# The first and the last batch tile of a recommendation tower in another order, and its weights loaded in descriptors of 1 KB

## The chip, the cores and the metric

One core of a Trainium2 chip runs the whole program, one launch, float32 in and out. The metric is the device time of one execution in microseconds, smaller is better. The engines are TensorE (PE in the rows, its weight loads PEld), VectorE (DVE), ScalarE (ACT), GpSimd (POOL) and SyncE (SP). Sixteen DMA engines serve all queues.

## What is computed

For each of 2048 samples, 27 embedding rows of 128 numbers are looked up in 27 tables. All pairwise products of the 27 rows are formed, put behind the rows and 16 dense inputs, and run through three layers.

```python
e = jnp.stack([tbl_0[ids[:, 0]], ..., tbl_26[ids[:, 26]]], axis=1)      # 2048 x 27 x 128
inter = jnp.einsum('bfd,bgd->bfg', e, e)[:, TRIU_I, TRIU_J]             # 351 products
h = jnp.concatenate([e.reshape(2048, -1), inter, dense_ctx], axis=1)    # 3823 columns
h = jnp.maximum(h @ W_top1 + b_top1, 0.0)                               # 3823 x 512
h = jnp.maximum(h @ W_top2 + b_top2, 0.0)                               # 512 x 256
y = h @ W_top3                                                          # 256 x 1
```

## The kernel before

The batch is cut into 16 tiles of 128 samples. The programs of all engines are unrolled over the tiles by over_unrolled (line 98), in the order in which each engine's step writes them; nothing is scheduled by the compiler, and semaphores tie the engines together. In step n an engine works on tile n and, beside it, finishes tile n - 1 (called prev).

**The rows.** GpSimd fetches the rows of a tile with one indirect DMA for each feature (line 351), 26 or 25 for a tile, in seven chunks, six of four features and a last one of two (SIZES, line 30). There is one buffer for a tile's rows: chunk q of the next tile is fetched when TensorE has transposed chunk q of this one (line 349). Two small tables are not gathered: for PICKED features VectorE builds one-hot columns out of the pick ids (make_hot, line 483), and TensorE multiplies them with the table held in SBUF (pick_rows, line 663). For pairs of tiles listed in SECOND both tables go that way, elsewhere only one. In the tiles of SIDE_TILES (line 58) one more feature, number 24, is fetched by SP, row by row with 128 small DMAs (fetch_side_rows, line 307), so that GpSimd has one gather less. Its buffers are two, so tile 13's rows wait for tile 9.

**A chunk.** TensorE transposes it into a PSUM bank (transpose_rows, line 641), ScalarE rounds it (embedding_hi, line 391), VectorE takes the remainder (embedding_lo, line 528) and copies the raw values into embT (embedding_raw, line 513). Then TensorE multiplies it with the weights in three passes, high by high, high by low and low by high (multiply_rows, line 691): three matmuls of 128x512 for each feature. There are two PSUM banks for chunks, so chunk q + 2 is transposed when chunk q has been read.

**The products.** When all of a tile is in embT, products (line 712) multiplies it with itself, a tiny matmul for each sample, in four bursts of 64 matmuls by the trace. Bursts 0 and 1 stand in the tile's own step (line 823), 2 and 3 in the next (lines 815 and 817). VectorE turns them round and packs them (products_by_sample, line 536; extras, line 547), TensorE transposes them (transpose_extras, line 731) and multiplies them (multiply_extras, line 745), ScalarE applies the first relu (relu1, line 411), TensorE transposes its result (transpose_h1, line 760), ScalarE and VectorE split it (h1_hi, line 418; h1_lo, line 566), and second_layer (line 767) waits for that split and multiplies it. last_layers (line 572) ends the sample. In the last tile the two chunks that end it are interleaved with its products by last_chunks (line 785); then a step without a tile runs the rest, serially.

**The weights.** SP loads them in 16 pairs of blocks of 512 KB, each partition's 4 KB in one piece (load_weights, line 285); from the fourth on a load waits until ScalarE has rounded the pair four places before it (W_AHEAD, line 63). ScalarE and VectorE split each pair during the first tile, in turn with the chunks (line 444), the last two pairs in the second. SP's queue also takes the first ids (line 296), which GpSimd waits for, the other ids, one of the two pick tables after the eighth pair (TABLE_AFTER, lines 62 and 300), and behind the weights b2, w3, the dense inputs, the second table and the side ids. The first pick ids are loaded by ScalarE before its first work (line 431), later ones when the earlier have been used (line 374).

Of the kernel before, what the change touches and what calls it, by code (L numbers as in the profile page):

```python
# [56 lines left out]

SIDE_TILES = [3, 5, 7, 9, 11, 13]
SIDE = PICKED_AT - 1
SIDE_BUFFERS = 2  # L60
SIDE_IDS_AT_ONCE = 16
TABLE_AFTER = 7
W_AHEAD = 4
BLOCK32 = 32

# [94 lines left out]
def build(nc, ids, pick_ids, side_ids, dense, tables, picked_tables, weights, b2, w3, out):  # L160
    with ExitStack() as ctx:
# [122 lines left out]
        def _(sp):  # L284
            def load_weights(j):
                if j >= W_AHEAD:

                    sp.wait_ge(w_hi_ready, j - W_AHEAD + 1)
                sp.dma_start(w_raw[:, 2 * j:2 * j + 2, :], weights[j].rearrange("p (k n) -> p k n", k=2)
                             ).then_inc(w_loaded[j], 16)  # L290

            def load_table(k):
# [5 lines left out]
            for j in range(W_PAIRS):  # L298
                load_weights(j)
                if j == TABLE_AFTER:  # L300
                    load_table(1)
            sp.dma_start(b2_sb[:, :], b2.partition_broadcast(P)).then_inc(small_loaded, 16)
# [57 lines left out]
        def _(act):  # L360
# [10 lines left out]
            def load_pick_ids(pair, k):  # L371
                if pair >= 1:

                    act.wait_ge(hot_ready, hots_before(pair) * HOT_BLOCKS)
                act.dma_start(pick_ids_sb[k][:, :], pick_ids[k, pair].partition_broadcast(P)
                              ).then_inc(pick_ids_loaded[k], 16)
# [47 lines left out]
            def step(tile, prev, n):  # L424
# [5 lines left out]
                if n == 0:  # L430
                    load_pick_ids(0, 1)
                    split_weights(0)
                    split_weights(1)
                for q in range(NQ):
                    if prev is not None and q == NQ - 1:
                        h1_hi(prev, n)
                    embedding_hi(tile, q)
                    if prev is not None and q == 4:
                        extras_hi(prev, n)
                    if prev is not None and q == 5:  # L440
                        relu1(prev, n)
                    if picks_taken_after(tile, q):
                        pick_halves_hi(tile.pair)
                    if n == 0:
                        for j in weights_after(q):
                            split_weights(j)
                        if q == 2:
                            split_table(1)
                    for j in late_weights_after(n, q):
                        split_weights(j)  # L450
                    if n == 2 and q == 3:
                        split_table(0)
                    if q == NQ - 1 and tile.t + 1 < TILES and (tile.t == 0 or tile.parity == 1):

                        pair = tile.pair + 1 if tile.t == 0 else tile.pair + 2
                        if pair < TILES // 2:
                            for k in picked_in(pair):
                                load_pick_ids(pair, k)
# [4 lines left out]
        def _(dve):  # L463
# [121 lines left out]
            def step(tile, prev, n):  # L585
# [8 lines left out]
                if n == 0:  # L594
                    split_weights(0)
                    split_weights(1)
                for q in range(NQ - 1):
                    if prev is not None and q == 3:
                        products_by_sample(prev, n)
# [24 lines left out]
                if picks_taken_after(tile, q):  # L624
                    pick_raw(tile)
                if prev is not None:
                    h1_lo(prev, n)
# [10 lines left out]
        def _(pe):  # L638
# [146 lines left out]
            def last_chunks(tile, prev, n):  # L785

                multiply_rows(tile, NQ - 2, end=1)
                products(tile, 0)
                products(tile, 1)
                second_layer(prev, n)  # L790
                products(tile, 2)
                products(tile, 3)
                multiply_rows(tile, NQ - 2, first=1)
                multiply_rows(tile, NQ - 1)

            def step(tile, prev, n):
# [6 lines left out]
                if prev is None:  # L803
                    transpose_rows(tile, 0)
                    transpose_rows(tile, 1)
                following = tile_of(n + 1)
                for q in range(NQ if n < TILES - 1 else NQ - 2):
                    multiply_rows(tile, q)
                    for pair, k, part, count in hots_in(tile, q):
                        pick_rows(pair, k, part, count)  # L810
                    if q == NQ - 1:
                        multiply_picks(tile)
                    if prev is not None:
# [4 lines left out]
                        if q == 3:  # L818
                            multiply_extras(prev, n)
                        if q == 5:  # L820
                            second_layer(prev, n)
                    if q >= NQ - 2:
                        products(tile, q - (NQ - 2))
                        transpose_rows(following, q - (NQ - 2))
                    else:
                        if n == TILES - 1 and q == NQ - 3:

                            multiply_picks(tile)
                        transpose_rows(tile, q + 2)
# [4 lines left out]
                if n == TILES - 1:  # L834
                    last_chunks(tile, prev, n)

            over_unrolled(pe, step)


# [44 lines left out]
```

## Time and profile before

| | us |
|---|---|
| three runs, median | 540.9 |
| three runs, lowest and highest | 538.77 to 541.46 |
| profiled execution, its own time | 537.51 |
| profiled execution, span | 535.9 |
| TensorE busy in the span | 504.4 (94%) |
| GpSimd busy in the span | 381.7 (71%) |
| VectorE busy | 264.1 (49%) |
| ScalarE busy | 120.5 (22%) |

The span runs from the first to the last instruction of the core; some 1.6 us of the execution's own time lie outside it. Times in the rows are counted from the span's start. Busy shares are means over stages that have different limits: the first tile is filled with the loading and splitting of weights, the middle repeats one tile's work, and the end is a chain of small steps. A GpSimd that is 71% busy is not a GpSimd with 29% to spare, since the time in which it issues a DMA doesn't count as busy. What an engine waited for is in the waits, and where it counted is in the chain of work that ended last.

### The profile page before, as it was taken

What the parts mean: (1) busy time and instruction counts of PE and PEld (TensorE: products, weight loads), DVE (VectorE), ACT (ScalarE), POOL (GpSimd) and SP (SyncE); (2) the same over time, 40 slices, a digit from 0 to 9 for tenths busy, and PEclk for the clock granted to TensorE, in tenths of its full rate; (3) what the DMA queues carried; (4) which work ended last, traced back from release to release, by engine and by line L of the source; (5) the groups of instructions that cost most, each with busy time, mean ns of one, the idle gap of its engine ahead of it and who ended that gap; (6) DMA issues with size and microseconds to landing.
All of it is one profiled execution on the core that took longest, in us unless ns stands there. A gap on an engine that the chain in (4) does not pass through costs nothing.

```text
span 535.9 us, 16901 instructions
## 1 busy us (share of the span) xinstructions
PE 504.4 (94%) x6440; PEld 414.2 (77%) x6440; DVE 264.1 (49%) x524; ACT 120.5 (22%) x215; POOL 381.7 (71%) x409
## 2 busy tenths in 40 slices
PE   0688999999999999999999999999999999999985
PEld 0566887778878888888888888788887888888874
DVE  2686644546354463536535452544636265354431
ACT  3894221211112111111211111121112112111111
POOL 5777777777777777777777777777777777777700
PEclk9999999999999999999999999999999999999999
DMA  7786232222222222222222223222232222222100
GB/s 265 234 263 196 54 76 56 53 57 57 62 58 56 53 56 77 56 54 57 56 63 57 57 54 74 57 56 54 57 76 54 56 57 53 53 55 57 51 7 2
DMA packets 19676, 39.47 MB, mean 74 GB/s; under 512 B 8038, under 2 KB 10860, under 8 KB 19596
## 3 DMA queue, kind: packets, MB, share of 16 engines
q0 software_dynamic: 12864, 26.37, 18.7%
q1 hardware_dynamic: 5004, 10.45, 5.9%
q10 hardware_dynamic: 1728, 1.57, 1.6%
q8 instruction: 51, 0.84, 0.7%
q14 instruction: 29, 0.24, 0.2%
HBM read 38.36 MB, written 0.01 MB: 72 GB/s over the span
## 4 chain that ended last, share of the span: by engine, by line
PE 81%; POOL 11%; issue 4%; DMA 3%; ACT 0%; DVE 0%; POOLq 0%; DVEq 0%
PE acc L657 18%; PE acc L661 18%; PE acc L658 18%; POOL rows L351 11%; PE trans L653 9%; PE gram L726 8%; DMA rows<-table,ids_sb 2%; PE picks L675 2%; PE picks L676 2%; PE misc L657 1%; PE misc L764 1%; PE misc L661 1%; PE misc L658 1%; PE misc L742 1%; DMA ids_sb<-ids 1%
## 5 line engine op out<-in xcount | busy, mean ns | idle before, releaser
L351 POOL DMA_INDIRECT rows<-table,ids_sb x402 | 380.9, 948 | 125.8 <-issue 120.4
L657 PE MATMUL acc<-w_hi,emb_hi 128*128 128x512 f32 x408 | 172.4, 423 | 0.0
L533 DVE TENSOR_TENSOR emb_lo<-trans,emb_hi 128x512 fp32r<-128x512 f32 (+2 forms) x112 | 71.8, 641 | 188.4 <-ACT emb_hi L402 188.4
L658 PE MATMUL acc<-w_lo,emb_hi 128*128 128x512 f32 x408 | 161.9, 397 | 2.0 <-issue 2.0
L661 PE MATMUL acc<-w_hi,emb_lo 128*128 128x512 f32 x408 | 162.3, 398 | 0.0
L402 ACT CAST emb_hi<-trans 128x512 fp32r<-128x512 f32 (+2 forms) x112 | 61.5, 550 | 338.7 <-PE trans L653 331.4
L661 PEld LDWEIGHTS acc<-w_hi,emb_lo 128*128 128x128 f32 x408 | 77.3, 189 | 19.1
L658 PEld LDWEIGHTS acc<-w_lo,emb_hi 128*128 128x128 f32 x408 | 77.9, 191 | 16.1 <-issue 2.4
L653 PE MATMUL trans<-ident,rows 128*128 128x128 f32 x402 | 66.6, 286 | 23.5 <-DMA rows<-table,ids_sb 22.9
L657 PEld LDWEIGHTS acc<-w_hi,emb_hi 128*128 128x128 f32 x408 | 77.7, 190 | 13.5
L524 DVE COPY embT<-trans 128x512 f32<-128x512 f32 (+2 forms) x112 | 72.6, 648 | 12.5 <-PE trans L653 12.5
L653 PEld LDWEIGHTS trans<-ident,rows 128*128 128x128 f32 x402 | 45.3, 142 | 32.1 <-issue 14.0
L726 PEld LDWEIGHTS gram<-embT 128*27 128x27 f32 x4096 | 44.6, 104 | 21.0 <-issue 16.1
L726 PE MATMUL gram<-embT 128*27 128x27 f32 x4096 | 53.5, 192 | 1.1 <-issue 0.4
L544 DVE STREAM_TRANSPOSE prod<-gram 128x864 f32<-128x864 f32 x16 | 31.2, 1949 | 20.9 <-PE gram L726 20.9
L495 DVE TENSOR_SCALAR hot<-pick_ids_sb,row_number 128x256 fp32r<-128x256 int32 x96 | 30.9, 377 | 10.9 <-PE picks L676 10.9
L675 PE MATMUL picks<-hot,table_hi 128*128 128x256 f32 x96 | 24.2, 282 | 0.0
L676 PE MATMUL picks<-hot,table_lo 128*128 128x256 f32 x96 | 24.2, 280 | 0.0
L657 PE MATMUL acc<-w_hi,second_hi 128*128 128x512 f32 x48 | 18.9, 395 | 0.6 <-ACT second_hi L409 0.6
L676 PEld LDWEIGHTS picks<-hot,table_lo 128*128 128x128 f32 x96 | 18.1, 188 | 1.4
L675 PEld LDWEIGHTS picks<-hot,table_hi 128*128 128x128 f32 x96 | 18.0, 188 | 1.4
L658 PE MATMUL acc<-w_lo,second_hi 128*128 128x512 f32 x48 | 19.1, 397 | 0.0
(63 smaller groups left out, 341.3 us busy)
## 6 DMA issues: line engine op xcount, KB each, us to landing
side_rows<-table SPq DMA_DIRECT2D x768, 0.5 KB
w_raw<-weights SPq DMA_DIRECT2D x16, 512.0 KB, 4.9
rows<-table,ids_sb POOLq DMA_INDIRECT x402
pick_ids_sb<-pick_ids ACTq DMA_DIRECT2D x12, 128.0 KB, 3.6
table_raw<-picked SPq DMA_DIRECT2D x2, 512.0 KB, 6.9
ids_sb<-ids SPq DMA_DIRECT2D x1, 195.0 KB, 4.1
b_sb<-b SPq DMA_DIRECT2D x1, 128.0 KB, 5.5
w_sb<-w SPq DMA_DIRECT2D x1, 128.0 KB, 6.6
```

Source lines behind the costliest of these rows:

```text
L351: nc.gpsimd.indirect_dma_start(rows[:, f, :], None, tables[f], bass.IndirectOffsetOnAxis(ap=ids_sb[:, tile.t * GATHERS + f:tile.t * GATHER ...
L402: nc.scalar.copy(emb_hi[b][:, :width], trans[b][:, :width]).then_inc(hi_ready, 1)
L524: nc.vector.tensor_copy(embT[tile.parity][:, :, features[0]:features[0] + count], trans[b][:, :count * P].rearrange("d (f s) -> d s f", f= ...
L533: nc.vector.tensor_tensor(emb_lo[b][:, :width], trans[b][:, :width], emb_hi[b][:, :width].bitcast(F32), ALU.subtract).then_inc(lo_ready, 1)
L544: nc.vector.transpose(prod[:, :].rearrange("p (f g) -> p g f", g=FEATURES), gram[:, :, 0:FEATURES].rearrange("p s g -> p g s")).then_inc(p ...
L653: last = nc.tensor.transpose(trans[tile.bank(q)][:, a * P:(a + 1) * P], of, ident[:, :])
L657: nc.tensor.matmul(into, hi, weight_hi, start=first, stop=False)
L658: nc.tensor.matmul(into, hi, weight_lo, start=False, stop=False)
L661: return nc.tensor.matmul(into, lo, weight_hi, start=False, stop=final)
L675: nc.tensor.matmul(into, table_hi[k][:, row, :], hot[count % 2][:, b, :], start=row == 0, stop=False)
L676: last = nc.tensor.matmul(into, table_lo[k][:, row, :], hot[count % 2][:, b, :], start=False, stop=row == ROW_BLOCKS - 1)
L726: last = nc.tensor.matmul(gram[BLOCK32 * c:BLOCK32 * c + FEATURES, s, 0:FEATURES], e, e, start=True, stop=True)
```

## The change

- A tile more, 15, gets its feature 24 from SP's row DMAs, so GpSimd issues one gather less, and SP 128 row DMAs more.
- Each load of weights is written as four pieces of 1 KB for each partition; the array in DRAM is laid out anew on the host so that the pieces are (c p) rows. What lands where in SBUF is the same.
- The first pick ids are loaded on SP's queue, after the eighth pair of weights and just ahead of the table, no longer by ScalarE at the start.
- Tile 0: TensorE transposes chunk 5 after the multiplication of chunk 4 and no longer after that of chunk 3.
- Tiles 1 to 14: TensorE's order stays; the code of the last two chunks is only written out.
- Tile 15: the multiplication of chunk 3 and what follows it move into last_chunks. h1 of tile 14 is transposed right after the multiplication of chunk 4, then chunks 5 and 6, then the second layer of tile 14 runs; then one feature of chunk 5 and one burst of products alternate four times; chunk 6 and the picks come last. ScalarE does relu1 and h1_hi of tile 14 in chunk 4's turn and VectorE h1_lo ahead of chunk 5, to match.

```diff
-SIDE_TILES = [3, 5, 7, 9, 11, 13]
+SIDE_TILES = [3, 5, 7, 9, 11, 13, 15]
+PIECES = 4
...
-                sp.dma_start(w_raw[:, 2 * j:2 * j + 2, :], weights[j].rearrange("p (k n) -> p k n", k=2)
+                sp.dma_start(w_raw[:, 2 * j:2 * j + 2, :].rearrange("p k (c n) -> p (k c) n", c=PIECES // 2),
+                             weights[j].rearrange("(c p) n -> p c n", c=PIECES)
                              ).then_inc(w_loaded[j], 16)
+            def load_first_pick_ids():
+                sp.dma_start(pick_ids_sb[1][:, :], pick_ids[1, 0].partition_broadcast(P)).then_inc(pick_ids_loaded[1], 16)
...
                 if j == TABLE_AFTER:
+                    load_first_pick_ids()
                     load_table(1)
...   (ScalarE)
-                    load_pick_ids(0, 1)
+                last_tile = n == TILES - 1
                 for q in range(NQ):
-                    if prev is not None and q == NQ - 1:
+                    if prev is not None and q == NQ - 1 and not last_tile:
                         h1_hi(prev, n)
                     embedding_hi(tile, q)
                     if prev is not None and q == 4:
                         extras_hi(prev, n)
-                    if prev is not None and q == 5:
+                        if last_tile:
+                            relu1(prev, n)
+                            h1_hi(prev, n)
+                    if prev is not None and q == 5 and not last_tile:
                         relu1(prev, n)
...   (VectorE)
+                    if last_tile and q == NQ - 2:
+                        h1_lo(prev, n)
...
-                if prev is not None:
+                if prev is not None and not last_tile:
                     h1_lo(prev, n)
...   (TensorE)
             def last_chunks(tile, prev, n):
-                multiply_rows(tile, NQ - 2, end=1)
-                products(tile, 0)
-                products(tile, 1)
+                multiply_rows(tile, NQ - 4)
+                multiply_extras(prev, n)
+                multiply_rows(tile, NQ - 3)
+                transpose_h1(prev, n)
+                transpose_rows(tile, NQ - 2)
+                transpose_rows(tile, NQ - 1)
                 second_layer(prev, n)
-                products(tile, 2)
-                products(tile, 3)
-                multiply_rows(tile, NQ - 2, first=1)
+                for burst in range(BURSTS):
+                    multiply_rows(tile, NQ - 2, first=burst, end=burst + 1)
+                    products(tile, burst)
                 multiply_rows(tile, NQ - 1)
+                multiply_picks(tile)
...   (TensorE, step)
-                for q in range(NQ if n < TILES - 1 else NQ - 2):
+                for q in range(NQ - 2 if n < TILES - 1 else NQ - 4):
                     multiply_rows(tile, q)
-                    for pair, k, part, count in hots_in(tile, q):
+                    hots = hots_in(tile, q)
+                    if n == 0 and q == NQ - 3:
+                        transpose_rows(tile, NQ - 2)
+                    for pair, k, part, count in hots:
                         pick_rows(pair, k, part, count)
...
+                    if n > 0 or q != NQ - 4:
                         transpose_rows(tile, q + 2)
...   (host)
-                                  ).reshape(W_PAIRS, 2, P, H1).transpose(0, 2, 1, 3).reshape(W_PAIRS, P, 2 * H1),
+                                  ).reshape(W_PAIRS, 2, P, PIECES // 2, 2 * H1 // PIECES).transpose(0, 1, 3, 2, 4
+                                            ).reshape(W_PAIRS, PIECES * P, 2 * H1 // PIECES),
```

## Rows read from the trace of the kernel before

**Rows 1.** Busy time by stage: window, sum, each engine, PE clock, DMA share, GB/s
```profile
0.00:36.00 36.00, 17.56 (x68) 13.67 (x69) 19.34 (x33) 25.46 (x39) 24.32 (x32) 0.95 0.78 253
...
500.00:536.00 36.00, 28.58 (x449) 22.73 (x447) 13.18 (x26) 5.07 (x10) 6.53 (x7) 1.00 0.07 17
```

**Rows 2.** TensorE's waits (total us, times, longest): whole span, then 62 to 140
```profile
PE trans L653 <- DMA rows<-table,ids_sb: 22.9, 10, 13.5
...
PE trans L653 <- DMA rows<-table,ids_sb: 1.3, 3, 0.6
```

**Rows 3.** Chain of work that ended last, in order of time: start, us, what
```profile
41.78 7.37 DMA rows<-table,ids_sb
...
127.04 2.46 DMA rows<-table,ids_sb
...
129.54 0.65 PE trans L653 x4
```

**Rows 4.** GpSimd's gathers: costliest groups (busy, mean ns, idle before), and its waits
```profile
L351 POOL DMA_INDIRECT rows<-table,ids_sb x402 | 380.9, 948 | 125.8 <-issue 120.4
...
POOL rows L351 <- PE trans L653: 1.8, 6, 0.3
```

**Rows 5.** DMA issues: size and median us from issue to landing
```profile
ids_sb<-ids SPq DMA_DIRECT2D x1, 13.0 KB, 4.1
...
out<-y SPq DMA_DIRECT2D x1, 8.0 KB, 1.5
```

**Rows 6.** DMA queues from 2.5 to 3.0 us: packets, MB, share of 16 engines
```profile
q10 hardware_dynamic: 38, 0.03, 33.2%
q1 hardware_dynamic: 34, 0.01, 21.5%
```

**Rows 7.** Timeline of the first tile: start, us, engine, line, operation, [idle before]
```profile
5.15 1.10 POOL L351 DMA_INDIRECT rows<-table,ids_sb  x1 [3.57 <-DMA ids_sb<-ids]
...
17.11 1.11 ACT L368 CAST gram<-w_raw 128x512 fp32r<-128x512 f32 x2
...
29.36 1.05 ACT L380 CAST table_hi<-table_raw 128x1024 fp32r<-128x1024 f32 x1
...
38.98 0.66 PE L653 MATMUL trans<-ident,rows 128*128 128x128 f32 x4 [1.24 <-DMA rows<-table,ids_sb]
...
45.21 0.60 ACT L368 CAST misc<-w_raw 128x512 fp32r<-128x512 f32 x1
...
49.19 0.66 PE L653 MATMUL trans<-ident,rows 128*128 128x128 f32 x4 [1.93 <-DMA rows<-table,ids_sb]
```

**Rows 8.** SP's DMA queue, from 8.0 to 8.5 us and from 44.5 to 45.0
```profile
q1 hardware_dynamic: 56, 0.20, 100.0%
...
q1 hardware_dynamic: 83, 0.08, 70.1%
```

**Rows 9.** Timeline of the last tile
```profile
510.06 0.60 PE L653 MATMUL trans<-ident,rows 128*128 128x128 f32 x4
...
514.79 0.60 PE L764 MATMUL misc<-ident,prod 128*128 128x128 f32 x4
...
516.04 0.69 DVE L569 TENSOR_TENSOR second_lo<-misc,second_hi 128x512 fp32r<-128x512 f32 x1 [0.64 <-ACT second_hi L422]
...
519.40 1.26 PE L726 MATMUL gram<-embT 128*27 128x27 f32 x127 [0.36 <-issue]
...
520.58 0.49 PE L657 MATMUL acc<-w_hi,emb_hi 128*128 128x512 f32 x1
520.71 1.86 DVE L544 STREAM_TRANSPOSE prod<-gram 128x864 f32<-128x864 f32 x1 [0.88 <-PE gram L726]
...
523.12 0.49 PE L658 MATMUL acc<-w_lo,emb_hi 128*128 128x512 f32 x1 [2.05 <-issue]
...
525.79 0.49 PE L742 MATMUL misc<-ident,extra 128*128 128x128 f32 x3
```

**Rows 10.** DMA queue of 16 KB packets, whole span
```profile
q8 instruction: 51, 0.84, 0.7%
```

## What I predict, and how

> **What bounds the kernel now.** I read the stages first, then the waits, then the chain, then the two ends. The windows show TensorE idle for 18.4 us of the first 36 us and for 7.4 us of the last 36 us [rows 1]; of the 31.5 us that it is idle in all (535.9 - 504.4) that leaves 5.7 us for everything between. The waits say why: TensorE waits for gathered rows, 22.9 us in ten waits, of which only 1.3 us in three waits fall between 62 and 140 us [rows 2]; the other seven, 21.6 us, come before 62 us, and none after 140. Those three small waits decide most. The chain shows the last of them: the gather issued at 127.04 us lands 2.46 us later, and the transpose starts at 129.54 [rows 3]. Behind it stands GpSimd, which issues one gather per 0.948 us plus 0.30 us, 402 times, and is never held back: its six waits for TensorE cost 1.8 us in all, 0.3 us each, the usual gap [rows 4]. So up to 129.5 us the pace is GpSimd's clockwork, begun when the ids landed (first gather at 5.15 us after 3.57 us of waiting for them [rows 7]); from there to about 510 us it is TensorE's own work; at the end a serial tail. A saving in the first tile that doesn't move GpSimd's start is given back at the later gather waits, the last at 129.5 us.
>
> **Sum.** Base: this execution took 537.51 us, its span 535.9 us. The three runs shown have the median 540.9 us (538.77 to 541.46); I add the change to that.
>
> **Pick ids off the start.** In the kernel before, ScalarE's queue loads 128 KB of pick ids at the very start, together with the 13 KB of first ids, which land 4.1 us after issue; the small store of the output lands in 1.5 us [rows 5]. Between 2.5 and 3.0 us the pick ids' queue took 33.2% of the DMA engines' time and the ids' queue 21.5% [rows 6]. Together 55%, so the engines were not full, and the ids lost something, but not half their rate. Bounds: nothing, and 4.1 - 1.5 = 2.6 us. I take 0.4 us, near the lower end by the unfilled engines: GpSimd starts at about 4.75 us and everything up to 129.5 us moves by **-0.4 us**, if TensorE gains at least as much in the first tile (next part). On SP the ids now go ahead of table 1 and of weight pairs 8 and on. That adds one issue of about 0.4 us and 128 packets near 20 us, by 70 ns each (38 packets in 33.2% of 16 engines for 0.5 us [rows 6]) 0.6 us of the 16 engines. ScalarE splits the table only at 29.36 us [rows 7], and pair 8 behind it, some 9 us after the table's issue: hidden. If that cover were gone it would cost about 1 us of ScalarE's chain, still under GpSimd's pace.
>
> **1 KB descriptors.** The same 8.4 MB in four times the packets. A 4 KB packet cost 143 ns of an engine (56 packets fill 100% of 16 engines for 0.5 us), a 1 KB packet in the stretch of b2 and w3 68 ns (83 take 70.1%) [rows 8]. For a row of 1 KB in the weights the bounds are 36 ns (a quarter of 143) and 68 ns; so a pair of 512 packets takes 1.14 to 2.2 us of all 16 engines. I take 50 ns, 1.6 us. With gathers taking about a fifth of the engines, that is 2.0 us a pair (2.7 us at 68 ns). ScalarE needs about 2.1 us for each pair (two copies in 1.11 us [rows 7], a third over as many elements), and 0.6 us for the half of each chunk, so 2.4 us a pair. The weights thus arrive at about the pace at which they are used. What is to be gained: the gather issued at 41.78 us landed 7.37 us later, against 2.46 us in the quiet stretch [rows 3], and TensorE waited 1.93 us for it at 49.19 us [rows 7]. If the finer packets let a gather through in 3 to 5 us, TensorE is 2 us earlier there. It can't keep that: at 129.5 us the gather comes when GpSimd has issued it. **0 us** on the end, 0.4 us kept through the term above.
>
> The Trainium skill (DMA: Bandwidth & Descriptors, Why small descriptors are slow) gives a fixed overhead of about 3 beats a packet of 32-byte beats; it speaks against the split: by it 4 x 35 beats instead of 131 would make a pair 7% longer, 1.22 us by my estimate, and the sum would be the same. The measured 68 ns for 1 KB is far more than that, so the row's price is my bound.
>
> **First tile on TensorE.** The transposes of chunk 5 (line 829 with q = 3) move behind the multiplication of chunk 4. They waited 1.24 us for their gathers at 38.98 us [rows 7]; now twelve matmuls of 0.23 us run in that time. What is late next is the split of chunk 5 on ScalarE and VectorE, which starts after them; picks of about 1 us cover part of it. Worth -0.3 to -1.2 us inside the first tile, given back as above: **0 us**.
>
> **Side row of tile 15.** One gather less (1.25 us of GpSimd near 507 us), where no PE wait for a gather is left: 0 us. SP issues 128 more row DMAs at about 0.5 us each, some 60 us after those of tile 13, done by about 495 us, before they are read: 0 us. If late, TensorE would wait at the transposes of chunk 6.
>
> **Last tile.** Up to the end of multiply_extras(14), at 510.06 us [rows 9], both orders do the same. Before: transposes of 5, multiplication of 4, picks, h1's transposes at 514.79, then 128 gram matmuls, the second layer, 128 more up to 520.6, and a stop of 2.05 us ahead of 523.12, put down to issue; extras are transposed at 525.79 [rows 9]. After, step by step:
> - multiply 4: eleven such matmuls lie between 523.12 and 525.79, 0.24 us each and 0.23 but for the first [rows 9]; so 12 x 0.23 = 2.8 us, to 512.9, h1's transposes and those of 5 and 6 to 513.9.
> - second_layer(14) waits for second_lo. From h1's transposes to the end of that subtraction the trace has 516.04 + 0.69 - 514.79 = 1.94 us [rows 9], so it starts at 514.9: a **new wait of 1.0 us** where the grams stood before. ScalarE and VectorE have the split of chunk 5 queued behind h1's; it is ready by 515.6, ahead of the second layer's end at 516.5.
> - four times one feature of chunk 5 and one burst: three matmuls about 0.9 us with the changes between shapes (an estimate: 3 x 0.23 and 0.1 at either side), a burst of 64 grams 0.62 us (half of 127 in 1.26 us [rows 9]). Without a stop the grams end at 522.6.
> - VectorE's transpose starts right behind the last gram and takes 1.86 us [rows 9]; with about 0.6 us for the copies (an estimate), extras can be transposed 2.45 us after a last gram. Chunk 6 and picks, 9 x 0.23 = 2.1 us, fit into this. So 525.1 without a stop: **-0.7 us**.
>
> **The stop.** TensorE's instructions seem to come by a queue of their own, 51 packets of 0.84 MB in all, 16 KB each [rows 10]. Over 6440 matmuls with a weight load each that is 65 bytes an instruction, so a packet holds about 128 matmuls. In the tail two stops lie just so far apart: 0.36 us ahead of 519.40, with one of 128 grams done, and 2.05 us, exactly 127 grams and one matmul later [rows 9]. The second block took 523.12 - 519.40 = 3.7 us, though it was used up in 1.4 us. In the new order 67 matmuls take 1.5 us, 128 take 2.1 to 2.9 us: still faster than 3.7 us. Counting matmuls from the common point (before: 171 to the first stop), block edges fall at 43, 171 and 299 of the new order, the grams run from 37 to 301: one edge just inside the first burst, one at the third's start, one two matmuls before the grams end. The first block is there by about 520.4 (stop 0.1 to 0.5 us), the next 3.8 us later, 524.2, so the grams end at about 524.2 and extras are transposed at 526.4 to 526.8, against 525.79: **+0.8 us**. The bounds are -0.7 (no stop) and +1.5 (each block 0.3 us later and the first stop whole).
>
> Together -0.4 + 0 + 0 + 0.8 = +0.4 us: 541.3 us.
>
> **Rivals.**
> 1. *No stop in the tail.* The mixed bursts give the fetch its time: -0.4 - 0.7 = -1.1 us, 539.8 us. For it: 67 matmuls in 1.5 us is little over half the old density. Against it: 3.7 us a block. Chance 0.2. The Trainium skill (Runtime: NRT & Kernel Launch, Instruction fetch mechanics) has blocks of 256 instructions, a buffer of 2048 for TensorE and a fetch that is mostly hidden; by that this rival would hold. The trace agrees on the block, but its stop of 2.05 us after some 270 matmuls speaks against so deep a buffer.
> 2. *Slower: weights too late.* If a 1 KB packet costs over about 72 ns of an engine, a pair takes over 2.9 us beside the gathers, and the fourteenth, which ScalarE splits at 45.2 us now, lands later than that [rows 7]. From there each ns costs 14 x 512 / 16 / 0.8 = 0.56 us of the first tile, of which TensorE's waits of 1.3 us before 130 us absorb some. At 80 ns: 8 x 0.56 - 1.3 = +3.2 us, 0.4 more with the tail, 544.5 us. Against: 68 ns measured. For it: the 70 ns of the pick ids are near that point. Chance 0.12.
> 3. *Faster: the ids land as a lone small DMA.* 2 us earlier and no stop: -2.7 us, 538.2 us. Against: the half-empty engines. Chance 0.08.
> 4. *The split does nothing* (packets stay at 4 KB): TensorE's waits in the first tile remain, GpSimd's pace stays, +0.4 us as forecast. It shares the forecast's time; its chance is in it.
>
> **How the numbers follow.** Forecast 0.60 (with rival 4), rival 1 0.20, rival 2 0.12, rival 3 0.08. Outside rivals 2 and 3 the unknown terms reach from -1.1 to +1.5 us around the median; the runs of before alone spread from 538.8 to 541.5. 538.0 to 543.5 holds the forecast, rival 1 and half of the two ends. A measurement of this kernel tells about 0.5%, 2.7 us, from no change: faster 0.07 (most of rival 3), slower 0.11 (most of rival 2), same 0.82.
>
> **What would show it.** First gather at 4.5 to 5.0 us and the first tiles' gathers moved by as much; w_raw in 1 KB packets; the wait at 49 us smaller, the last of the later ones, at 129 us, larger; a wait of about 1 us ahead of the second layer near 514 us; a stop inside or right after the last burst. I am wrong if GpSimd starts over 1 us earlier, if ScalarE waits for weights after 15 us, or if the grams run without a stop.

## The result, and the profile after

Fourteen runs of each kernel side by side: 536.74 us (534.46 to 538.16) after, 539.68 us (536.65 to 541.46) before. The ratio is 0.9948, interval 0.993 to 0.9966: 2.8 us faster, where I had forecast 541.3 us and no change. 536.74 lies below the range. Of the 4.6 us between forecast and measurement 1.2 lie in the base: I counted from 540.9 us, the median of three runs, and fourteen give 539.68.

The profiled execution of after took 536.86 us (span 535.1), that of before 537.51 us, 2.2 us under its kernel's median. So the two traces side by side show only part of the gain, and I read them by place.

Busy time by stage of after (columns as in [rows 1]; the second stretch is one microsecond shorter than there):

```profile
0.00:36.00 36.00, 18.07 (x65) 14.16 (x66) 20.35 (x36) 25.27 (x38) 26.17 (x33) 0.91 0.85 260
...
500.00:535.00 35.00, 29.14 (x447) 22.62 (x446) 13.08 (x26) 5.16 (x10) 5.20 (x6) 1.00 0.05 14
```

GpSimd is busy 26.17 us of the first 36 against 24.32, since it starts earlier; TensorE works only 0.5 to 0.6 us more in either stretch. The start, first as a timeline row of GpSimd, then as the DMA issue of the first ids (size, median us to landing), then SP's queue from 1.5 to 2.0 us (packets, MB, share of 16 engines), and last, of the kernel before, the pick ids' queue (q10) and SP's (q1) from 2.0 to 2.5 us:

```profile
2.87 1.10 POOL L358 DMA_INDIRECT rows<-table,ids_sb  x1 [1.29 <-DMA ids_sb<-ids]
```

```profile
ids_sb<-ids SPq DMA_DIRECT2D x1, 13.0 KB, 1.8
```

```profile
q1 hardware_dynamic: 118, 0.01, 18.1%
```

```profile
q10 hardware_dynamic: 33, 0.03, 25.1%
q1 hardware_dynamic: 24, 0.00, 3.9%
```

The ids land in 1.8 us instead of 4.1 [rows 5], and the first gather runs at 2.87 us instead of 5.15 [rows 7]. With nothing beside them the ids move 118 packets in half a microsecond; beside the pick ids it is 24, though the 16 engines are only 29% busy there. A packet of the ids takes no longer: 3.9% of 16 engines for 0.5 us, over 24 packets, is 13 ns, and 18.1% over 118 is 12 ns. This is the largest difference of the two traces.

TensorE's waits for gathers (total us, times, longest), over the span and from 62 to 140 us, the last of them in the timeline, and one piece of the chain of work that ended last:

```profile
PE trans L665 <- DMA rows<-table,ids_sb: 19.5, 7, 11.7
...
PE trans L665 <- DMA rows<-table,ids_sb: 1.6, 4, 0.6
```

```profile
28.14 1.11 PE L665 MATMUL trans<-ident,rows 128*128 128x128 f32 x4 [3.57 <-DMA rows<-table,ids_sb]
...
128.94 0.66 PE L665 MATMUL trans<-ident,rows 128*128 128x128 f32 x4 [0.38 <-DMA rows<-table,ids_sb]
```

```profile
21.75 6.35 DMA rows<-table,ids_sb
```

The small waits up to 129 us are still there, so GpSimd's clockwork sets the time up to the last one, as before [rows 2, 3]. The gather behind the wait at 28.14 us took 6.35 us to land beside 1 KB pieces.

The tail, from the timeline; the first row is where it begins in the kernel before, the others are of after:

```profile
509.36 0.86 PE L661 MATMUL acc<-w_hi,second_lo 128*128 128x512 f32 x3
```

```profile
508.97 0.86 PE L673 MATMUL acc<-w_hi,second_lo 128*128 128x512 f32 x3
...
512.47 0.60 PE L776 MATMUL misc<-ident,prod 128*128 128x128 f32 x4
...
514.47 0.39 PE L669 MATMUL misc<-w_hi,second_hi 128*128 128x256 f32 x1 [0.85 <-DVE second_lo L578]
...
522.34 0.13 PEld L738 LDWEIGHTS gram<-embT 128*27 128x27 f32 x2 [0.22 <-issue]
522.61 1.95 DVE L553 STREAM_TRANSPOSE prod<-gram 128x864 f32<-128x864 f32 x1 [5.26 <-PE gram L738]
...
525.07 0.55 PE L754 MATMUL misc<-ident,extra 128*128 128x128 f32 x3 [0.22 <-DVE extra L567]
```

The second layer waits 0.85 us, and a stop of 0.22 us stands before the last two gram matmuls. As the length of the tail I take the time from the start of the last three matmuls of multiply_extras(14), 508.97 here and 509.36 before, to the transposes of tile 15's extras: 525.07 - 508.97 = 16.10 us, against 525.79 - 509.36 = 16.43 us [rows 9].

### The profile page after: what moved, and what is told of

Read it like the earlier page. It is cut to its first block, busy times and chain, and to the rows that moved or that the text cites. A ratio compares the mean times of both kernels' runs of the same rounds, so it can differ in the third digit from the quotient of the medians.

```text
span 535.1 us, 17293 instructions
## 1 busy us (share of the span) xinstructions
PE 508.0 (95%) x6440; PEld 415.5 (78%) x6440; DVE 263.1 (49%) x524; ACT 120.7 (23%) x215; POOL 382.7 (72%) x408
## 3 DMA queue, kind: packets, MB, share of 16 engines
q10 hardware_dynamic: 1584, 1.44, 1.5%
## 4 chain that ended last, share of the span: by engine, by line
PE 66%; POOL 21%; issue 7%; DMA 3%; ACT 1%; DVE 1%; ACTq 0%; POOLq 0%; DVEq 0%
POOL rows L358 21%; PE acc L669 15%; PE acc L673 15%; PE acc L670 15%; PE trans L665 7%; PE gram L738 7%; DMA rows<-table,ids_sb 2%; PE picks L687 1%; PE picks L688 1%; PE misc L776 1%; PE misc L669 1%; PE misc L673 1%; PE misc L670 1%; PE misc L754 1%; DVE w_lo L484 0%
## 5 line engine op out<-in xcount | busy, mean ns | idle before, releaser
L738 PE MATMUL gram<-embT 128*27 128x27 f32 x4096 | 54.8, 192 | 1.0 <-issue 0.2
L687 PEld LDWEIGHTS picks<-hot,table_hi 128*128 128x128 f32 x96 | 18.1, 189 | 1.7 <-DVE hot L504 0.2
L578 DVE TENSOR_TENSOR second_lo<-misc,second_hi 128x512 fp32r<-128x512 f32 x16 | 11.1, 692 | 16.9 <-ACT second_hi L428 16.7
L688 PEld LDWEIGHTS picks<-hot,table_lo 128*128 128x128 f32 x96 | 18.1, 188 | 1.4
```

Of the source, the lines that this page charges most:

```text
L687: nc.tensor.matmul(into, table_hi[k][:, row, :], hot[count % 2][:, b, :], start=row == 0, stop=False)
L688: last = nc.tensor.matmul(into, table_lo[k][:, row, :], hot[count % 2][:, b, :], start=False, stop=row == ROW_BLOCKS - 1)
L738: last = nc.tensor.matmul(gram[BLOCK32 * c:BLOCK32 * c + FEATURES, s, 0:FEATURES], e, e, start=True, stop=True)
```

## The experiments

Every kernel was run beside the kernel before on one chip; kernels of a group share a chip and the runs of before. In the group of ids_only, pieces_only, last_only and before_again before took 539.43 us, in that of after_whole, after_ids_first, after_dense_first and before_shift 539.46 us, in the last one 538.84 us. The columns below are of the one profiled execution of each.

| kernel | ratio to before (interval) | first gather, us | last gather wait near 130 us, ends at | tail, us |
|---|---|---|---|---|
| before | | 5.15 | 129.54 | 16.43 |
| before_again | 1.0001 (0.9985 to 1.0017) | 5.42 | 131.47 | 15.82 |
| pieces_only | 1.0001 (0.9983 to 1.0018) | 5.75 | 130.65 | 16.96 |
| last_only | 0.9993 (0.9979 to 1.0007) | 5.52 | 131.32 | 16.68 |
| after_ids_first | 1.0001 (0.9988 to 1.0013) | 5.15 | 130.71 | 16.95 |
| ids_only | 0.9958 (0.9939 to 0.9976) | 2.66 | 128.05 | 15.55 |
| after | 0.9948 (0.993 to 0.9966) | 2.87 | 128.94 | 16.10 |
| after_whole | 0.9952 (0.9934 to 0.997) | 2.86 | 128.27 | 16.68 |
| after_dense_first | 0.9962 (0.9947 to 0.9976) | 3.40 | 128.60 | 16.06 |
| distinct_ids | 0.9969 (0.9952 to 0.9985) | 3.38 | 128.57 | 16.19 |
| before_shift | 0.9959 (0.9945 to 0.9974) | 5.17 | 130.14 | 14.09 |
| ids_shift | 0.9921 (0.9894 to 0.9948) | 2.66 | 127.99 | 14.04 |

**Each part alone.** ids_only is before with only the pick ids moved:

```diff
+            def load_first_pick_ids():
+                sp.dma_start(pick_ids_sb[1][:, :], pick_ids[1, 0].partition_broadcast(P)).then_inc(pick_ids_loaded[1], 16)
...
                 if j == TABLE_AFTER:
+                    load_first_pick_ids()
...
-                    load_pick_ids(0, 1)
```

> The kernel before with one edit: the first pick ids are loaded on SP's queue beside the table. Theory A (the start of GpSimd's gathers sets the time up to 130 us): first ids land about 1.8 us after issue and no longer 4.1, the first gather starts at 2.9 us, and the run is 2.0 to 2.5 us faster than before, ratio about 0.996. Theory B (the 1 KB descriptors bring it) and theory C (the last tile brings it): no change, ratio 1.000.

pieces_only is before with the four pieces of the weights alone:

```diff
-                sp.dma_start(w_raw[:, 2 * j:2 * j + 2, :], weights[j].rearrange("p (k n) -> p k n", k=2)
+                sp.dma_start(w_raw[:, 2 * j:2 * j + 2, :].rearrange("p k (c n) -> p (k c) n", c=PIECES // 2),
+                             weights[j].rearrange("(c p) n -> p c n", c=PIECES)
```

> The kernel before with one edit: each load of weights in descriptors of 1 KB. Theory A: the first gather stays at 5.15 us and the run is within 0.7 us of before. Theory B: the gathers of the first tile land sooner and the run is 2 us or more faster. The loads themselves at 52 ns a packet take about 1.7 us of the 16 engines each, against 1.14.

last_only is before with the last tile's order, its side row and the code that goes with them (the parts of the diff under last_tile and last_chunks), without the first tile's reorder:

> The kernel before with the last tile's new order and the side rows of tile 15 alone. Theory A: from the end of the extras' multiplication to the transposes of the next extras 15.4 us and no longer 15.7; the run is 0.2 to 0.7 us faster, ratio 0.999. Theory C: 2 us or more faster.

before_again is the kernel before, unchanged:

> The kernel before, unchanged, to see what two profiles of one kernel differ by and what a ratio of 1 measures as. Expected: ratio 1.000 within 0.2%; GpSimd's first gather again near 5.15 us, and slow gathers (over 1.05 us) at other places than in the first profile; the stop of about 2 us in the last tile again at the same instruction.

ids_only alone has the gain, 2.3 us. The pieces and the last tile can't be told from nothing; last_only missed its expectation, its tail is 16.68 us and not 15.4. The six kernels of the table with an early start have the end of their last gather wait at 127.99 to 128.94 us (mean 128.4); the six without have it at 129.54 to 131.47 us (mean 130.6). So the two and a bit microseconds of the start pass through some 100 gathers to the end of that stage. Before and before_again differ by 1.9 us there though they are the same kernel: one profiled pair couldn't have shown this.

What scatters is GpSimd itself. A few gathers take it longer than 1.03 us, where the others take 0.94. If their excess over 0.94 us is summed up to that wait (0.4 us in before, 2.1 in before_again and in after), then the end of the wait, less the start of the first gather, less this sum, is 123.8 to 124.1 us in all twelve traces of the table. This is the clockwork in numbers. It also says why the profiled pair shows only 0.60 us there (128.94 against 129.54): 1.7 of the 2.28 us went to slow gathers that the first profile of before happened not to have.

One tail of the table can't be compared with the others. In pieces_only TensorE's granted clock is 0.50 (1.2 GHz) from 524.7 to 527.2 us (columns as in [rows 1]), and its 128x512 matmuls start 0.43 us apart and not 0.23; that makes this tail about 1.2 us longer:

```profile
524.70:527.20 2.50, 2.50 (x7) 1.86 (x6) 0.00 (x0) 0.00 (x0) 0.00 (x0) 0.50 0.00 0
```

The part from the other side, after with each of the two gone. after_whole takes the weights whole again (the reverse of the diff of pieces_only); after_ids_first loads the pick ids on ScalarE at the start again (the reverse of that of ids_only):

> The changed kernel with the weights again in one piece of 4 KB for each partition. Theory A (only the early start of the gathers counts): same as the changed kernel, ratio to before 0.995, first gather near 2.9 us. Rival B (the finer descriptors are what lets the early start be used, since the first tile's gathers land sooner): ratio 0.998 or above, with waits for gathers near 48 us of 1 us or more.

> The changed kernel with the first pick ids again on ScalarE's queue at the start; all else as changed. Theory A: first ids land 4 us after issue, first gather at 5.2 to 5.7 us, ratio to before 0.999 to 1.000: the rest of the change is worth nothing that can be measured. Rival B or C: 0.997 or below.

Without the pieces the gain stays; without the move of the pick ids it is gone, with the whole rest of the change in place. The rest is worth nothing that these runs can see.

**Why were the ids slow?** Either any 128 KB on a second queue holds them up, or these 128 KB do: every partition's descriptor reads the same row of DRAM. after_dense_first puts the dense inputs, also 128 KB but 128 different rows, on ScalarE's queue at the start:

```diff
+                    act.dma_start(dense_sb[:, :], dense[:, :]).then_inc(dense_loaded, 16)
...
-            sp.dma_start(dense_sb[:, :], dense[:, :]).then_inc(dense_loaded, 16)
```

> The changed kernel with the dense inputs (128 rows of 1 KB, each from another place, where the pick ids are one row read 128 times) loaded on ScalarE's queue at the start. Theory D (any 128 packets on a second queue hold up the first ids, by sharing what feeds the engines): ids land 3.5 to 4.1 us after issue, ratio to before 0.999 to 1.000. Rival E (it is the reading of one row 128 times that is slow): ids land at 1.8 to 2.3 us, ratio 0.995 to 0.996.

distinct_ids leaves the pick ids in their place and lays them out in DRAM once for each partition:

```diff
-                act.dma_start(pick_ids_sb[k][:, :], pick_ids[k, pair].partition_broadcast(P)
+                act.dma_start(pick_ids_sb[k][:, :], pick_ids[k, pair]
...
-        "pick_ids": ids[:, PICKED].reshape(TILES // 2, PAIR, len(PICKED)).transpose(2, 0, 1),
+        "pick_ids": np.broadcast_to(ids[:, PICKED].reshape(TILES // 2, PAIR, len(PICKED)).transpose(2, 0, 1)[:, :, None],
+                                    (len(PICKED), TILES // 2, P, PAIR)),
```

> The kernel before with one edit: the pick ids lie in DRAM once for every partition, so that each of the 128 descriptors of a load reads a row of its own; the load stays at ScalarE's start. Theory E (reading one row 128 times is what is slow): the first ids land 2.2 to 2.6 us after issue, first gather at 3.2 to 3.6 us, ratio 0.996 to 0.9975, and the pick ids of the middle land in clearly under 3.6 us. Theory D (any 128 KB on a second queue at the start holds them up): first gather at 5.1 to 5.5 us, ratio 0.999 to 1.001.

DMA issues of distinct_ids, then of after_dense_first, then of after_ids_first:

```profile
pick_ids_sb<-pick_ids ACTq DMA_DIRECT2D x12, 128.0 KB, 2.1
...
ids_sb<-ids SPq DMA_DIRECT2D x1, 13.0 KB, 2.4
```

```profile
dense_sb<-dense ACTq DMA_DIRECT2D x1, 128.0 KB, 2.2
...
ids_sb<-ids SPq DMA_DIRECT2D x1, 13.0 KB, 2.4
```

```profile
pick_ids_sb<-pick_ids ACTq DMA_DIRECT2D x12, 128.0 KB, 3.7
...
ids_sb<-ids SPq DMA_DIRECT2D x1, 13.0 KB, 4.1
```

The same bytes in the same place on the same queue: read from one row they land in 3.7 us (the median of the twelve loads of pick ids) and the first ids in 4.1 us; read from 128 rows, 2.1 and 2.4 us. The 2.4 us of after_dense_first lie just above the range of rival E. The ids alone took 1.8. So some 0.6 us of the 2.3 are the price of a second queue, and 1.7 us that of reading one row 128 times. distinct_ids gets 0.9969 with nothing moved at all.

**The tail's stops.** before_shift is before with 64 tiny matmuls at TensorE's start, while it waits for the first rows (each of the 32 calls makes two; they go to a PSUM bank that is written anew before it is read):

```diff
             pe.wait_ge(ident_ready, 1)
+            for _ in range(32):
+                nc.tensor.matmul(picks[:FEATURES, :FEATURES], ident[:, :FEATURES], ident[:, :FEATURES], start=True, stop=True)
```

> The kernel before with 32 small matmuls on TensorE at its start, 64 in the trace's count, about 1 us in which TensorE has nothing to do. Theory F (the stop in the last tile is instruction supply in blocks of 128 matmuls): all block edges move by 64 matmuls, the stop of 2 us behind the last gram goes; one of 0.5 to 1 us comes in the middle of the second run of 128 grams; from the end of the extras' multiplication to the next extras' transposes 14.6 to 15.3 us and no longer 15.6 to 16.4; ratio to before 0.998 to 0.999. Rival G (the stop belongs to the change of shape from grams to 128x512 matmuls, or to the place): 2 us at the same instruction, ratio 1.000.

Timeline of its tail:

```profile
520.60 0.72 PE L728 MATMUL gram<-embT 128*27 128x27 f32 x63 [0.34 <-issue]
521.38 1.95 DVE L544 STREAM_TRANSPOSE prod<-gram 128x864 f32<-128x864 f32 x1 [0.85 <-PE gram L728]
...
524.15 0.49 PE L744 MATMUL misc<-ident,extra 128*128 128x128 f32 x3
```

64 matmuls at 2 us into the kernel move the stop 500 us later by 64 matmuls: it stood behind the products, now it stands 63 before their end. The stop of 2.05 us [rows 9] is gone, the tail is 2.3 us shorter than that of before (1.5 to 2.3 us shorter than the four tails of this order at full clock), and the kernel 2.2 us faster. That TensorE gets its instructions in blocks of 128 matmuls with their weight loads is shown by this, and the places counted from it held. The gain is larger than the expectation had it.

ids_shift joins this to ids_only:

> The kernel before with two edits alone: its first pick ids on SP's queue behind the eighth pair of weights, and 64 small matmuls (32 lines of code, two each) at TensorE's start. Theory A plus F (the gathers' start and the place of the instruction blocks act at different ends of the kernel, so the two gains add): first gather at 2.7 to 2.9 us, last gather wait near 128 us, no stop of about 2 us in the tail, 4.0 to 4.6 us faster than before, ratio 0.991 to 0.993, and so about 1.7 us faster than the changed kernel. Rival (one gain is swallowed by the other's place): ratio 0.995 to 0.997.

Timeline of its tail:

```profile
518.56 0.72 PE L731 MATMUL gram<-embT 128*27 128x27 f32 x63 [0.28 <-issue]
...
522.11 0.49 PE L747 MATMUL misc<-ident,extra 128*128 128x128 f32 x3
```

The two gains add: 534.21 us in six runs, ratio 0.9921, 4.3 us faster than before. It has the lowest time of this study, with six lines changed, though its interval and that of after overlap.

**The new order's own costs.** after_h1_early takes away the second layer's wait; after_h1_shift also moves the block edges behind the products:

```diff
-                multiply_rows(tile, NQ - 3)
+                multiply_rows(tile, NQ - 3, end=2)
                 transpose_h1(prev, n)
+                multiply_rows(tile, NQ - 3, first=2)
...   (after_h1_shift also)
+            for _ in range(60):
+                nc.tensor.matmul(picks[:FEATURES, :FEATURES], ident[:, :FEATURES], ident[:, :FEATURES], start=True, stop=True)
```

> The changed kernel with one edit: in the last tile h1 of tile 14 is transposed after two of the four features of chunk 4, not after all. If the second layer's wait of 0.85 us is on the path: wait near 0, the tail from the extras of tile 14 to the extras of tile 15 is 15.2 to 15.4 us against 16.1, and 0.7 to 0.9 us faster than the changed kernel. If the refill of instructions sets the end instead: the wait goes, the stop ahead of the last two products grows from 0.22 us to 0.7 to 1.1 us, and the tail stays at 15.8 to 16.2 us.

> The kernel after_h1_early with 120 small matmuls more at TensorE's start, which puts the block edges at 51, 179 and 307 of the last tile's count: the last one lies six matmuls behind the products, under VectorE's transpose. Theory F: no stop of over 0.3 us in the products, tail 14.9 to 15.3 us, 0.8 to 1.2 us faster than the changed kernel, ratio to before 0.992 to 0.994. If the refill's pace sets the end wherever the edges lie: tail 15.8 to 16.2 us.

Timeline of the tail of after_h1_early, then of after_h1_shift, and the stretch from 8 to 20 us of either, in the same order (columns as in [rows 1]):

```profile
507.04 0.86 PE L673 MATMUL acc<-w_hi,second_lo 128*128 128x512 f32 x3
...
511.44 0.36 PE L669 MATMUL misc<-w_hi,second_hi 128*128 128x256 f32 x1
...
520.08 0.24 PE L738 MATMUL gram<-embT 128*27 128x27 f32 x2 [0.78 <-issue]
...
522.80 0.55 PE L754 MATMUL misc<-ident,extra 128*128 128x128 f32 x3 [0.22 <-DVE extra L567]
```

```profile
508.48 0.86 PE L675 MATMUL acc<-w_hi,second_lo 128*128 128x512 f32 x3
...
519.04 0.66 PE L740 MATMUL gram<-embT 128*27 128x27 f32 x55 [0.31 <-issue]
...
523.77 0.55 PE L756 MATMUL misc<-ident,extra 128*128 128x128 f32 x3 [0.25 <-DVE extra L567]
```

```profile
8.00:20.00 12.00, 5.42 (x19) 4.35 (x20) 7.48 (x12) 8.90 (x14) 9.26 (x10) 1.00 0.85 250
```

```profile
8.00:20.00 12.00, 4.55 (x14) 3.61 (x15) 6.56 (x11) 7.95 (x14) 9.26 (x10) 0.50 0.78 241
```

In after_h1_early the second layer runs without a wait, and the stop grows from 0.22 to 0.78 us: of the 0.85 us the tail gains 0.34 (522.80 - 507.04 = 15.76 us), just under the range for the refill. In after_h1_shift the last block edge lies behind the products, the only stop in them stands 120 matmuls earlier than in after_h1_early, and the tail is 523.77 - 508.48 = 15.29 us. The ratios are 0.9951 (0.9935 to 0.9966) and 0.9942 (0.9921 to 0.9963), so the times don't tell the two apart.

The matmuls at the start may have a price, too. In the one trace of each, the tail of after_h1_shift begins 1.44 us later than that of after_h1_early (508.48 against 507.04). Its 120 matmuls run from 1.53 to 6.28 us, then TensorE is idle until 12.79, and from 8 to 20 us its granted clock is 0.50 (1.2 GHz), where after_h1_early has 1.00. Between 62 and 140 us it waits for no gather any more: here TensorE and not GpSimd sets the pace. First gather and slow gathers alone would have made it 0.6 us later (2.81 + 1.32 against 2.67 + 0.83); the cause of the rest, the clock or another, is open, and the medians of the times, 535.80 and 536.15 us, leave little room for it. before_shift and ids_shift also have 0.50 from 12 to 16 us, but they still wait for gathers up to 130.14 and 127.99 us, as their twins without the matmuls do; there it costs nothing.

With the wait gone and the edges moved the new order is still 1.2 us longer than the old order with its edges moved (14.09 and 14.04).

## Why the prediction was wrong

**What bounds the kernel** held. The last small gather wait decides how much of the first tile counts, and a start that came 2.3 us earlier arrived there: 2.2 us on the average of six traces against six.

**Pick ids off the start: the step that failed.** The term was -0.4 us, with bounds 0 and -2.6; measured -2.28 us by the first gather, and -2.3 us by the time of ids_only. I chose the end near zero because the two queues filled 55% of the engines [rows 6], as if a DMA could be slow only for want of an engine. The ids were slow while most of the engines were free and while their own packets were as short as ever: 13 ns each beside the pick ids, 12 ns alone. What differed is how many came in half a microsecond, 24 against 118. So the time is lost between the packets, where neither the share of busy engines nor the length of a packet shows it. Nor is the 21.5% of [rows 6] that of the first ids: 27 of the 34 packets are theirs, and five of the second load of ids (195 KB, 1.56 KB a packet), which follows on SP's queue from 2.51 us, make up most of it. distinct_ids says what held the ids up: the repeated reads of one row. By what path, no trace shows. The pick ids' own landing in the quiet middle was a hint that I had: 3.6 us for 128 KB, where separate rows take 2.1. Rival 3 was this case in its first half, the early ids, and I gave it 0.08 by the same argument; its second half, a tail without a stop, did not come.

**1 KB descriptors.** 0 us, and pieces_only shows 1.0001. The price of a packet held too; 28 to 29 us of after, where the pieces fill the engines:

```profile
q1 hardware_dynamic: 308, 0.31, 99.8%
```

That is 16 x 998 ns / 308 = 52 ns, where I took 50. Rival 2, late weights, needed over 72 ns. The 143 ns that I read for a 4 KB packet was too low: six of the 56 packets of [rows 8] are under 512 B, and the other 50 fill the engines at some 160 ns each, so four pieces of 1 KB cost 208 ns of an engine where one of 4 KB cost 160. What I hoped for inside the first tile, that finer packets let gathers through sooner, did not come: from 4 to 48 us the median gather lands in 4.2 us in after and 4.4 in pieces_only, against 3.9 in before_again and 4.4 in ids_only, whose weights are whole. Since it was worth nothing at the end, that doesn't show in the time. The wait at 49 us is gone in after, but in ids_shift too, whose weights are whole; after_ids_first, with the pieces and the late start, still waits 2.21 us at 49.52 us. So it went with the earlier gathers.

**First tile, side row.** 0 us each. after_ids_first, which has both, shows 1.0001 with the pieces and the last tile; the side row brought no wait at the transposes of chunk 6.

**Last tile.** Foreseen: h1's transposes at 512.9 less 0.4 (the tail begins 0.39 us earlier in after), measured 512.47; a new wait of 1.0, measured 0.85; second layer at 514.9, measured 514.47 + 0.39 = 514.86; extras 2.45 us behind the last gram, measured 525.07 - 522.61 = 2.46; block edge two matmuls before the grams end, and there it is. The term was +0.8 us. The profiled pair shows -0.33 (16.10 against 16.43), but that is no more than the scatter of single tails: the five of the new order in the table take 16.06 to 16.95 us (mean 16.5), the four of the old order at full clock 15.55 to 16.43 (mean 16.0). By its time, last_only is 0.4 us faster than before, with an interval from 1.1 faster to 0.4 slower. So no gain of the new order is shown, and the traces speak for a small loss. **The second step that failed is the length of the stop**: I had it hold the grams until 524.2, and it ended at 522.34 + 0.39 = 522.7; in the other four traces it ended up to 0.85 us later, still ahead of the forecast. The pace was right, the start of the count wrong. Instruction packets appear in the DMA strip of after from 516 to 524 us (slices of 0.2 us) and of before from 516 to 526 us (0.25 us):

```profile
GB/s 0 82 0 0 0 0 0 0 0 0 0 0 0 0 0 0 0 0 0 82 0 0 0 0 0 0 0 0 0 0 0 0 0 0 0 0 0 82 0 0
```

```profile
GB/s 0 0 66 0 0 0 0 0 0 0 0 0 0 0 0 0 0 66 0 0 0 0 0 0 0 0 0 0 0 0 0 0 0 66 0 0 0 0 0 0
```

In after they come at about 516.2, 519.9 and 523.5 us, in before at 516.5, 520.4 and 524.3: 3.5 to 3.9 us apart, near the 3.7 I used. In the tails of before, after and twelve experiments I found 16 such stops, and each ended 2.4 to 2.9 us behind one of these packets (before: 519.39 and 523.12; after: 522.34). I had taken the third burst's edge as reached with a stop and added a whole refill to that. It was passed without one: its packet had come at 516.2, well ahead of the burst at 519.94, and the packet for the next edge came 3.7 us behind that one, not 3.7 us behind the burst. after_h1_early shows the same pace from the other side: its packet came 10.6 us after the start of its tail, against 10.9 in after, and its tail is 0.34 us shorter, although 0.85 us of waiting were gone.

The Trainium skill (Runtime: NRT & Kernel Launch, Instruction fetch mechanics) states blocks of 256 instructions and a fetch that is mostly hidden. before_shift bears out the block: 128 matmuls with 128 weight loads. The fetch is not hidden here: moving its edges was worth 2.2 us. Rival 1, for which that page stood, needed a tail without a stop; the six traces of the new order whose edges were not moved have one each, of 0.20 to 0.99 us.

**Sum.** Forecast -0.4 + 0 + 0 + 0.8. Measured -2.2 to -2.3 us for the start, and for the last tile -0.4 by the time of last_only or +0.5 by the means of the tails; together -1.7 to -2.7 us. The measured gain is 2.8 us, its interval 1.8 to 3.8 us, which takes in the start alone.

## What to carry to other kernels

A load whose DMA lands late while the engines are half empty is not explained by their share: count how many of its packets come in half a microsecond, and compare that with the same load alone. When the clockwork of one engine bounds a stage, as GpSimd's does here, the wait ahead of its first step is worth its whole length, so give that load the queues to itself, and don't read one DRAM row once for every partition beside it. Ahead of a serial tail of tiny matmuls, count where the instruction blocks end; a few idle matmuls at the start can move the edge out of it. Then look at the granted clock of the first stage, and at whether a later wait still hides what it costs.

## What the runs showed of the hardware

- A broadcast load, 128 descriptors of one DRAM row of 1 KB, lands in 3.6 us and holds a small load on another queue to 4.1 us; with 128 copies in DRAM it is 2.1 and 2.4 us. The small load's packets take 13 ns either way. Where in the memory the reads meet was not tried.
- Adding 64 matmuls at the start of a program made it 2.2 us faster, since it moved a stop for instructions 64 matmuls on.
- 120 tiny matmuls at the start, and an idle stretch of 6.5 us behind them, left TensorE's granted clock at 0.50 from 8 to 20 us; without them it was 1.00 (after_h1_shift, after_h1_early).
- Some gathers took GpSimd over 1.03 us instead of 0.94, at much the same numbers from run to run (the 22nd in before, the 22nd, 74th and 88th in before_again, the 21st, 74th and 88th in after), which the expectation of before_again had otherwise; in after the longest takes 1.84 us, at 95.22 us. Up to the last gather wait they cost 2.1 us in after, 2.1 in before_again and 0.4 in the first profile of before, which accounts for 1.7 of the 1.9 us between the last two there. Their cause is open.
